# Two halves of the batches for the last block's experts and the second layer behind them

## The chip, the cores and the metric
One core of one Trainium2 chip, everything in fp32. The metric is device time in microseconds of one execution.

## The reference
Two layers on x of 8 batches, 256 tokens and 128 features, each with an adaLN modulation (shift, scale and gate for each batch, from SiLU(c) times a 128 x 768 matrix):
```
layer 0  h = LN(x)*(1+scale)+shift
         q,k,v = conv4(silu(h W)), q and k normalized; gates a, b = sigmoid(h W)
         per head (16 of 8): S = a*S - a*b*(S k)k' + b*v k'; o = q S     (over 256 tokens)
         x += gate * (o Wo);  h = LN(x) modulated
         8 experts of 128 -> 512 -> 128 on every token, weighed by a softmax over the best two
         x += gate * (h + sum_e w_e * expert_e(h))
layer 1  h = LN(x) modulated; xi = conv4(h Win); A = h Wdec
         chunks of 64 tokens: decayed sums of xi by cumulated A, divided by their norm; Wout
         x += gate * that;  h = LN(x) modulated
         x += gate * (gelu(h Wx + b) Wc + b)    (Wx, Wc are products of 9 butterfly stages each)
```
With batches as one axis throughout, a batch never meets another one.

## The kernel before, in words
Features lie on the 128 partitions; a tile's columns are batch times token. The tokens are cut into five blocks (TWS, line 17: 32, 32, 64, 64, 64 tokens, so 256 columns in blocks 0 and 1 and 512 in 2 to 4). `ncols(w)` (line 65) is a block's columns, `tiles(w)` (line 77) how many 128-column tiles that is, and `mixed` (line 81) counts the expert mixes done.

Layer 0, per block: LN (`center` L585 and `variance` L594 on PE, `ln_square` L1110 and `ln_scale` L1119 on ScalarE, `ln` L1717 on DVE, `modulate` L1131 on ScalarE, one call for each of the 8 batches), projections, convolution, key products, `solve`, then `chunk` (L1811) for every 8 tokens: four DVE instructions that depend on the chunk before. POOL makes products of decays (`decay_products` L2151), normalized keys (`keys` L2173) and reads the state (`read_state` L2203). SP stores solved keys to HBM and spreads them over partitions (`spread_keys`, `spread_solved`, L497 and L511).

Experts: PE's work for a block is 32 slots (`slot`, L774). Slot s takes quarter q of expert e = s // 4: `first` (L743), one matmul of 128 hidden features over all columns into psF0 or psF1, and `second` (L755), a part of the expert before: for each tile of 128 columns four matmuls into psS0 or psS1. ScalarE applies SiLU from psF into `hid` (`hidden`, L1283), and DVE adds the weighed result into `acc` (`mix_expert`, L1838). `second` of an expert needs all four of its hidden tiles. The last expert's `second` runs in the first four slots of the next block. `experts_back` (L784) turns the sum, DVE and POOL add it to x (L1892, L2227).

Layer 1 runs once for 64 tokens (index v, 0 to 3), always at 512 columns: LN, `ssd_in` (L793), `ssd_decay` (L1914), `ssd_exp` on ScalarE, `ssd_mix` (L1947), `ssd_norm`, `ssd_out`, LN, `ffn_up` (four matmuls that alternate between X0 and X1, with a Gelu each), `ffn_down`, residual, store. What v needs is done after the block that holds its tokens, so layer 1 of v = 0 to 2 runs beside later experts; v = 3 comes behind all of them. There PE gets `fill` matmuls (L823), whose result nobody reads.

At the start, the 18 butterfly stages are folded into two weight matrices (`fold`, 0 to 8, on PE and ScalarE), from fold matrices that SP loads into a ring of 8.

The order of calls on each engine is written out by hand (PE from line 829, ScalarE 1335, DVE 1984, POOL 2244, SP 535). Every engine runs its list strictly in order and waits on semaphores; nothing overtakes. ScalarE loads a table whenever the next function is in another set (`table`, L1092).

Of the kernel before, what the change touches and what calls it, by code (L numbers as in the profile page):

```python
# [80 lines left out]
def mixed(w, e=0):  # L81

    return EXPERTS * sum(tiles(i) for i in range(w)) + (e * tiles(w) if e else 0)
# [16 lines left out]
def last_window(v):  # L100

    return [w for w in range(W) if v in finished(w)][0]


def ln_order():

    order = [("front", 0), ("front", 1), ("front", 2), ("moe", 0)]
    for r in range(W + 1):
        v = [v for v in finished(r - 1)] if r > 0 else []
        if v:  # L110
            order.append(("ssd", v[0]))
        if r + 3 < W:
            order.append(("front", r + 3))
        if r + 1 < W:
            order.append(("moe", r + 1))
        if v:
            order.append(("ffn", v[0]))
# [6 lines left out]
def program(nc, xT, mats, consts, cols, cT, wmod, wo_rep, rw2, rb2, be2, we1, we2, lower, w_exp,  # L124
            w_con, fold_mats, scratch, outT):
    ctx = ExitStack()
    with ctx:
# [286 lines left out]

        def rows(ap):

            return ap.rearrange("p (r t) -> p r t", t=HALF)
# [21 lines left out]
        def per_b(i, l=0, n=BW):  # L439

            return mod[:, 6 * l + i, :].unsqueeze(2).broadcast_to([P, NB, n])

        def ln_tile(key):
# [5 lines left out]
            if kind == "moe":  # L449
                return xw(i), bt(h2[i % 2][:, 0:ncols(i)]), ncols(i), (SB, CB, 0)  # L450
            return xv(i), bt(hS[:, :]), NB * BW, ((SA, CA, 1) if kind == "ssd" else (SB, CB, 1))
# [4 lines left out]
        bank = {"A": psA, "B": psB, "F0": psF[0], "F1": psF[1], "S0": psS[0], "S1": psS[1], "X0": X0, "X1": X1}  # L456

# [10 lines left out]
        def _(sp):  # L468
            def loads():

                off = 0
                for n in range(W):
# [3 lines left out]
                    if n == 0:  # L476
                        sp.dma_start(C[:, :, :], consts).then_inc(s_const_in, 16)
                        sp.dma_start(csil[:, :, :], cT).then_inc(s_mod_in, 16)
                        sp.dma_start(wm[:, :, :], wmod).then_inc(s_mod_in, 16)
                        sp.dma_start(col[:, :], cols).then_inc(s_col_in, 16)  # L480
                        sp.dma_start(M[:, :, :], mats).then_inc(s_mat_in, 16)
                sp.dma_start(wxT[:, :, :], w_exp).then_inc(s_fold_in, 16)
# [28 lines left out]
            def spread_solved(w):  # L511
# [5 lines left out]
                for i, h in enumerate(halves(w)):  # L517
                    if h > 1:
                        sp.wait_ge(s_prod_done, CPH * (h - 1))
                    elif h == 1:  # L520
                        sp.wait_ge(s_mod_mm, 1)
# [6 lines left out]
            def stored():  # L528
                sp.wait_ge(s_stored, 16 * NV)

            def store(v):
                sp.wait_ge(s_x4_done, v + 1)
                sp.dma_start(outT[:, v, :].rearrange("p (b t) -> p b t", b=NB), xv(v)).then_inc(s_stored, 16)

            loads()
            fold_load(8)
            fold_load(11)
            fold_load(9)
            fold_load(10)
# [1837 lines left out]
```

## Time and profile before

| | us |
|---|---|
| median of 2 runs | 568.98 (566.41 and 571.55) |
| the profiled execution, its own time | 566.26 |
| span of its trace, first to last instruction | 564.3 |
| mean granted TensorE clock | 0.942 of 2.4 GHz |

Busy times are of single engines and overlap. The end of a matmul is modelled, so a busy PE isn't PE at its peak; its pace is read from the starts. An fp32 matmul shows as two MATMUL instructions. In a timeline, the bracket at a row's end is the engine's idle time just before it and what ended it. The rows on which the prediction rests stand in a section of their own, below.

### The profile page before, as it was taken

The numbers are of one execution on the slowest core, as the hardware profiler recorded it, in microseconds if no ns is written. First come the engines' busy times: TensorE is split into PE (matmuls) and PEld (weight loads), VectorE is DVE, ScalarE is ACT, GpSimd is POOL, SyncE is SP. The second block draws the span as 40 slices with busy tenths as digits, with TensorE's granted clock in tenths as the row PEclk, the third lists the DMA queues.
The fourth block names the chain that finished last, engine by engine and source line by source line (L and its number), as shares of the span: only waits on it lengthen the run. The fifth ranks groups of instructions, "written<-read, shape, count | busy, mean of one in ns | idle before, by whom it ended". The sixth has DMA issues, their size and how long they took to land.

```text
span 564.3 us, 6530 instructions
## 1 busy us (share of the span) xinstructions
PE 462.9 (82%) x2110; PEld 314.2 (56%) x2110; DVE 376.6 (67%) x663; ACT 393.0 (70%) x661; POOL 193.3 (34%) x188
## 2 busy tenths in 40 slices
PE   5576676669977778799887998999999899987865
PEld 4465564357656555566655664677656576652321
DVE  1317858698979999799999778899522175110820
ACT  3788927775898567698853998765998856864243
POOL 0150871298108892038794101732002000011001
PEclk9989678877999999899997998999999999997989
DMA  7636537314080202720050044000000000000000
GB/s 201 238 123 157 163 90 303 85 55 114 23 187 1 83 12 74 165 46 1 20 150 0 1 114 96 20 2 0 1 1 20 0 2 1 0 17 3 1 0 19
DMA packets 35473, 36.49 MB, mean 65 GB/s; under 512 B 12904, under 2 KB 30832, under 8 KB 35184
## 3 DMA queue, kind: packets, MB, share of 16 engines
q1 hardware_dynamic: 35152, 31.88, 21.2%
q10 hardware_dynamic: 288, 4.19, 1.9%
q8 instruction: 17, 0.28, 0.2%
q14 instruction: 16, 0.13, 0.1%
HBM read 31.61 MB, written 3.28 MB: 62 GB/s over the span
## 4 chain that ended last, share of the span: by engine, by line
PE 34%; DVE 22%; ACT 15%; POOL 11%; issue 9%; DMA 2%; SPq 2%; POOLq 0%; DVEq 0%; ACTq 0%
PE psF L751 8%; PE psS L769 8%; PE psB L708 4%; DVE XX L1809 3%; DVE norm L1806 3%; DVE U L1826 3%; DVE T L1824 3%; ACT L1099 3%; DVE T L1828 3%; ACT L1097 3%; ACT hid L1291 2%; POOL G L2165 2%; PE psM L819 2%; PE psM L812 2%; ACT hS L1140 2%
## 5 line engine op out<-in xcount | busy, mean ns | idle before, releaser
L769 PEld LDWEIGHTS psS<-we2s,hid 128*128 128x128 f32 x1024 | 136.5, 196 | 61.1 <-issue 46.8
L751 PE MATMUL psF<-h,we1s 128*128 128x512 f32 (+1 forms) x320 | 140.7, 532 | 13.8 <-ACT hid L1291 12.1
L769 PE MATMUL psS<-we2s,hid 128*128 128x128 f32 x1024 | 138.9, 280 | 10.6 <-DVE acc L1847 5.4
L1291 ACT ACTIVATE hid<-psF,col 128x512 f32<-128x512 f32 (+1 forms) x160 | 93.2, 598 | 57.5 <-PE psF L751 56.7
L751 PEld LDWEIGHTS psF<-h,we1s 128*128 128x128 f32 x320 | 55.6, 201 | 41.3 <-ACT hid L1291 21.3
L2214 POOL TENSOR_TENSOR QS<-H,qn 128x512 f32<-128x512 f32 x32 | 44.8, 1414 | 95.2 <-DVE H L1834 86.0
L1847 DVE SCALAR_TENSOR_TENSOR acc<-psS,gate,acc 128x128 f32<-128x128 f32 x128 | 36.2, 339 | 33.7 <-PE psS L769 33.7
L1834 DVE TENSOR_TENSOR_SCAN H<-A,T 128x576 f32<-128x576 f32 x32 | 55.4, 1731 | 1.1
L1099 ACT ACT_TABLE_LOAD x41 | 52.6, 1283 | 0.7
L1824 DVE TENSOR_TENSOR T<-wrep,H 128x648 f32<-128x648 f32 x32 | 33.6, 1050 | 14.4 <-DMA wrep<-XX 13.9
L1826 DVE TENSOR_REDUCE U<-T 128x64 f32<-128x576 f32 x32 | 38.6, 1207 | 1.1
L1097 ACT ACT_TABLE_LOAD x30 | 38.5, 1283 | 0.5
L708 PE MATMUL psB<-QS,worep 128*128 128x256 f32 x128 | 32.2, 408 | 7.5 <-POOL QS L2214 6.9
L2236 POOL TENSOR_TENSOR x<-x,brS 128x512 f32<-128x512 f32 x4 | 5.9, 1464 | 90.7 <-DVE brS L1982 90.7
L2197 POOL TENSOR_TENSOR zb<-bg,kn 128x192 f32<-128x192 f32 (+10 forms) x35 | 32.4, 959 | 0.4
L708 PEld LDWEIGHTS psB<-QS,worep 128*128 128x128 f32 x128 | 25.7, 206 | 12.1 <-POOL QS L2214 7.6
L1777 DVE SCALAR_TENSOR_TENSOR zb<-p,col,zb 128x512 f32<-128x512 f32 (+1 forms) x45 | 25.5, 637 | 9.5 <-ACT zb L1195 9.5
L1828 DVE TENSOR_TENSOR T<-krep,U 128x512 f32<-128x512 f32 x32 | 30.6, 957 | 1.1
L590 PE MATMUL psA<-x,C 128*128 128x512 f32 (+3 forms) x36 | 18.9, 608 | 14.1 <-DMA C<-consts_dram 5.9
L2240 POOL TENSOR_TENSOR brS<-brS,mod 128x512 f32<-128x512 f32 x4 | 4.2, 1042 | 73.7 <-ACT brS L1333 73.7
L2165 POOL TENSOR_TENSOR G<-G,ag 128x64 f32<-128x64 f32 (+10 forms) x35 | 28.2, 807 | 2.4
L1117 ACT ACTIVATE sq<-psA 128x512 f32<-128x512 f32 (+3 forms) x18 | 9.8, 544 | 26.8 <-PE psA L590 26.8
(195 smaller groups left out, 764.8 us busy)
## 6 DMA issues: line engine op xcount, KB each, us to landing
wrep<-scratch_dram SPq DMA_DIRECT2D x64, 144.0 KB, 3.5
krep<-scratch_dram SPq DMA_DIRECT2D x64, 128.0 KB, 3.0
hid<-fold_mats_dram SPq DMA_DIRECT2D x22, 256.0 KB, 4.4
we1s<-we_dram ACTq DMA_DIRECT2D x1, 2048.0 KB, 8.0
we2s<-we_dram ACTq DMA_DIRECT2D x1, 2048.0 KB, 12.5
wrep<-XX SPq DMA_DIRECT2D x8, 144.0 KB, 3.4
outT_dram<-x SPq DMA_DIRECT2D x4, 256.0 KB, 2.6
scratch_dram<-XX SPq DMA_DIRECT2D x3, 288.0 KB, 2.1
```

What stands on the lines that cost most here:

```text
L708: last = mm(psB[:, at:at + HC], worep[:, e, :], QS[:, e, :], start=(e == 0), stop=(e == DH - 1))
L751: mm(bank[name][:, 0:ncols(w)], we1s[:, e, k * P:(k + 1) * P], h2[w % 2][:, 0:ncols(w)], start=True, stop=True).then_inc(s_hid_mm, 1)
L769: last = mm(bank[name][:, t * P:(t + 1) * P], hid[n % 2][:, k, t * P:(t + 1) * P], we2s[:, e, k, :], start=(k == 0), stop=(k == HT - 1))
L1097: nc.scalar.preload_act_table_set(LN_EXP)
L1099: nc.scalar.preload_act_table(kind)
L1291: nc.scalar.activation(hid[x_ % 2][:, k, 0:c], psF[n % 2][:, 0:c], ACT.Silu, bias=pc("be1", HT * e + k)).then_inc(s_hid_done, 1)
L1824: v_.tensor_tensor(T9[:, :, :, :], wv, prev.unsqueeze(3).broadcast_to([P, DH + 1, NB, C9]), ALU.mult).then_inc(s_prod_done, 1)
L1826: v_.tensor_reduce(U[:, :, :], T9[:, :, :, 1:].rearrange("p e b i -> p b i e"), AX.X, ALU.add).then_inc(s_u_delta, 1)
L1828: v_.tensor_tensor(T9[:, 0:DH, :, 1:], kv, U[:, :, :].unsqueeze(1).broadcast_to([P, DH, NB, CH]), ALU.mult).then_inc(s_outer_done, 1)
L1834: v_.tensor_tensor_scan(H[g % NH_][:, 0:DH, :, :].rearrange("p e b i -> p (e b i)"), A9[g % NA][:, :, :, :].rearrange("p e b i -> p (e b i)"),
L2165: g_.tensor_tensor(Gw(n, j)[:, :, 1:], Gw(n, j + 1), a[:, :, j + 1:j + 2].broadcast_to([P, bc, CH - 1 - j]), ALU.mult).then_inc(s_g_done, 1)
L2214: g_.tensor_tensor(o, H[g % NH_][:, 0:DH, :, 1:], q, ALU.mult).then_inc(s_qs_done, 1)
```

## The change
1. A unit of expert work is now an entry of MP (block, first batch, last batch), a unit of layer 1 an entry of VP. All entries hold 8 batches but the last block's, which is two entries of 4 batches: 256 columns for each operation. NM is 6 (for 5 blocks), NQ 5 (for 4). Every helper of the experts, the router and layer 1 takes its columns and batches from there.
2. In the two halves, two hidden tiles of 256 columns share a bank (`hidden_bank`), and ScalarE waits until both are in it.
3. The state update at the end of `ssd_mix` is left out for the last 64 tokens, where nobody reads it.
4. Modulation in two parts: shift and scale of layer 0's first LN from the first 256 columns of wmod, at once; the other ten matmuls into X1, from a later transfer. Loads are reordered for it, and the expert weights (two transfers of 2 MB, issued by ScalarE) are issued behind `projected(0, 3)` instead of `projected(2, 1)`.
5. The written order of all five lists is new. Around the start and the end by much (below), between them mostly by one or two places.

```
+MP = [(w, 0, NB) for w in range(W - 1)] + [(W - 1, 0, NB // 2), (W - 1, NB // 2, NB)]
+VP = [(v, 0, NB) for v in range(NV - 1)] + [(NV - 1, 0, NB // 2), (NV - 1, NB // 2, NB)]
+        def hidden_bank(w, n):
+            if w < NM - 2:
+                return n % 2, 0, n + 1
+            return n // 2 % 2, n % 2 * mcols(w), n // 2 * 2 + 2
...
             def first(w, e, k):
                 n = HT * (EXPERTS * w + e) + k
-                name = f"F{n % 2}"
+                i, at, whole = hidden_bank(w, n)
+                name, c = f"F{i}", mcols(w)
...
-                free(name)
-                mm(bank[name][:, 0:ncols(w)], we1s[:, e, k * P:(k + 1) * P], h2[w % 2][:, 0:ncols(w)], start=True,
+                if at == 0:
+                    free(name)
+                mm(bank[name][:, at:at + c], we1s[:, e, k * P:(k + 1) * P], h2[w % 2][:, 0:c], start=True,
                    stop=True).then_inc(s_hid_mm, 1)
-                read[name] = s_hid_done, n + 1
+                read[name] = s_hid_done, whole
...
             def hidden(w, e, k):
-                act.wait_ge(s_hid_mm, n + 1)
+                i, at, whole = hidden_bank(w, n)
+                act.wait_ge(s_hid_mm, whole)
...
-                nc.scalar.activation(hid[x_ % 2][:, k, 0:c], psF[n % 2][:, 0:c], ACT.Silu,
+                nc.scalar.activation(hid[x_ % 2][:, k, 0:c], psF[i][:, at:at + c], ACT.Silu,
```
Start, the loads and PE (the same first calls, `-` before and `+` after, each list in its order):
```
-  x0, C, csil, wm (all 768 KB), col, M, x1 to x4, w_exp, w_con, 8 fold matrices
+  x0, C, csil, col, wm (first 128 KB), M, wm (rest, two transfers), x1 to x4, w_exp, w_con, 8 fold matrices
-PE  center(f0) variance(f0) modulation project(0,0..4) fold(0) square_sums(0) center(f1) fold(1)
-    variance(f1) fold(2) key_products(0,0..3) center(f2) project(1,0) fold(3) project(1,1) fold(4)
-    fold(5) project(1,2..4) variance(f2) square_sums(1) fold(6) fold(7) key_products(1,0) fold(8)
-    key_products(1,1)
+PE  center(f0) first_modulation variance(f0) project(0,0..4) center(f1) modulation square_sums(0)
+    variance(f1) fold(0) fold(1) key_products(0,0..3) project(1,0) center(f2) fold(2) project(1,1)
+    fold(3) project(1,2) project(1,3) variance(f2) project(1,4) fold(4) square_sums(1) fold(5..7)
+    key_products(1,0) fold(8) key_products(1,1)
```
ScalarE now does `projected(1, 4)` ahead of `ln_scale(f2)`; DVE does `carry_hf(1)`, `convolve(0)` ahead of the rest of the modulation; POOL does `keys(1)` ahead of `read_state(0, 0)`; SP does `spread_keys(0)` ahead of the fold matrices behind the eighth.

End, PE and ScalarE (ssd3, ffn3 the first half, ssd4, ffn4 the second; moe5 the LN of the second expert half):
```
+PE  slot(4,*) with center/variance(ssd2, moe5, ffn2), ssd_in/out(2), router(5), logits(5) among them
+    ffn_up(2,0..1) gate_rows(5) slot(5,0..1) ffn_up(2,2) slot(5,2) ffn_up(2,3) ffn_down(2) slot(5,3)
+    fill(16) slot(5,4) experts_back(4) router_bias(5) slot(5,5..7) center(ssd3) slot(5,8) variance(ssd3)
+    slot(5,9..11) ssd_in(3) slot(5,12..15) fill(1) slot(5,16..22) ssd_out(3) slot(5,23) center(ffn3)
+    variance(ffn3) slot(5,24..31) fill(10) slot(6,0..2) experts_back(5) fill(21) ffn_up(3,0) ffn_up(3,1)
+    center(ssd4) ffn_up(3,2) variance(ssd4) fill(17) ffn_up(3,3) ffn_down(3) ssd_in(4) fill x11
+    ssd_out(4) center(ffn4) variance(ffn4) fill x2 ffn_up(4,0..3) ffn_down(4) fill x4
+ACT hidden(5,0,*) to (5,7,*), with ln_square(ssd3) behind (1,2), ln_scale(ssd3) (1,3), modulate(ssd3) (2,0),
+    ssd_in(3) (2,3), ssd_exp(3) (3,3), ssd_norm(3) (4,3), ln_square and ln_scale(ffn3) (5,3)
+    modulate(ffn3) ffn_act(3,0) ffn_act(3,1) ln_square(ssd4) ffn_act(3,2) ln_scale(ssd4) ffn_act(3,3)
+    modulate(ssd4) ffn_out(3) ssd_in(4) ssd_exp(4) ssd_norm(4) ln(ffn4) ffn_act(4,0..3) ffn_out(4)
```
Before, the last block's slots and the tail behind it were: slot(4,0) to slot(4,31) and slot(5,0..3) with layer 1 of v = 2 among them, then experts_back(4), LN, ssd_in(3), 13 fills, ssd_out(3), LN, ffn_up, ffn_down(3).

## Rows read from the trace of the kernel before
**Rows 1.** The page's part 1: busy us (share of the span) xinstructions of each engine
```profile
PE 462.9 (82%) x2110; PEld 314.2 (56%) x2110; DVE 376.6 (67%) x663; ACT 393.0 (70%) x661; POOL 193.3 (34%) x188
```

**Rows 2.** Busy time by stretch: length, PE, PEld, DVE, ACT, POOL, PEclk, DMA, GB/s
```profile
360.00:414.80 54.80, 53.69 (x271) 37.29 (x270) 42.76 (x72) 40.62 (x67) 15.15 (x12) 1.00 0.00 1
414.80:506.70 91.90, 85.41 (x424) 55.59 (x423) 31.06 (x86) 68.77 (x103) 8.20 (x7) 1.00 0.02 4
506.70:564.30 57.60, 39.93 (x80) 15.29 (x80) 18.07 (x34) 19.85 (x37) 5.87 (x5) 0.90 0.04 10
```

**Rows 3.** Timeline of the tail: start us, us, engine line op tiles xcount
```profile
506.71 1.13 DVE L1847 SCALAR_TENSOR_TENSOR acc<-psS,gate,acc 128x128 f32<-128x128 f32 x4 [2.60 <-PE psS L769]
...
511.79 1.61 PE L590 MATMUL psA<-x,C 128*128 128x512 f32 x2 [2.38 <-POOL x L2232]
...
523.86 1.22 DVE L1917 TENSOR_TENSOR_SCAN ssdb<-segm,ssdb 128x512 f32<-128x512 f32 x1 [5.59 <-ACT ssdb L1301]
...
536.64 0.63 ACT L1317 ACTIVATE ssdb<-ssdb 128x512 f32<-128x512 f32 x1 [4.78 <-DVE ssdb L1964]
...
550.41 4.04 PE L812 MATMUL psM<-hS,wx 128*128 128x512 f32 x8 [1.52 <-ACT hS L1140]
...
558.12 0.69 ACT L1333 ACTIVATE brS<-psM,dbias 128x512 f32<-128x512 f32 x1 [2.93 <-PE psM L819]
```

**Rows 4.** Groups by form (DVE's from its own list): busy us, mean ns | idle before
```profile
L1291 ACT ACTIVATE hid<-psF,col 128x512 f32<-128x512 f32 x96 | 64.3, 684 | 37.7 <-PE psF L751 37.1
...
L1291 ACT ACTIVATE hid<-psF,col 128x256 f32<-128x256 f32 x64 | 28.8, 468 | 19.8 <-PE psF L751 19.6
...
L2232 POOL TENSOR_TENSOR x<-x,brS 128x512 f32<-128x512 f32 x3 | 3.8, 1266 | 0.2
...
L2232 POOL TENSOR_TENSOR x<-x,brS 128x256 f32<-128x256 f32 x2 | 1.5, 730 | 0.2
...
L1731 DVE TENSOR_TENSOR hS<-psA,sq 128x512 f32<-128x512 f32 x8 | 5.5, 683 | 32.8 <-ACT sq L1129 32.8
...
L1731 DVE TENSOR_TENSOR h<-psA,sq 128x256 f32<-128x256 f32 x2 | 0.8, 416 | 1.1 <-ACT sq L1129 1.1
```

**Rows 5.** Timeline: ScalarE's read of two 256-column tiles; two slots' starts on PE
```profile
118.55 0.84 ACT L1291 ACTIVATE hid<-psF,col 128x256 f32<-128x256 f32 x2
...
452.89 1.02 PE L751 MATMUL psF<-h,we1s 128*128 128x512 f32 x2
...
454.64 1.02 PE L751 MATMUL psF<-h,we1s 128*128 128x512 f32 x2
```

**Rows 6.** Timeline: ScalarE's visit to the Ln/Exp table and PE's wait behind it
```profile
461.66 1.28 ACT L1097 ACT_TABLE_LOAD   x1
...
462.95 0.62 ACT L1306 ACTIVATE EE<-EE 128x504 f32<-128x504 f32 x1
...
466.03 1.26 ACT L1291 ACTIVATE hid<-psF,col 128x512 f32<-128x512 f32 x2
...
466.77 1.13 PE L751 MATMUL psF<-h,we1s 128*128 128x512 f32 x2 [1.46 <-ACT hid L1291]
```

**Rows 7.** Timeline of the start: first modulate, block 1's gate and decay products, chunks
```profile
16.16 2.55 ACT L1140 ACTIVATE hf<-hf,mod 128x33 f32<-128x33 f32 x8 [4.89 <-DVE hf L1731]
...
56.89 0.47 ACT L1181 ACTIVATE bg<-psS,hab 128x256 f32<-128x256 f32 x1
...
58.05 0.32 POOL L2160 TENSOR_SCALAR na<-ag 128x32 f32<-128x32 f32 x1 [18.45 <-issue]
...
58.86 0.83 DVE L1824 TENSOR_TENSOR T<-wrep,H 128x648 f32<-128x648 f32 x1 [2.57 <-DMA wrep<-XX]
...
84.97 0.69 DVE L1790 TENSOR_TENSOR G<-psS,G 128x160 f32<-128x160 f32 x3 [2.86 <-PE psS L647]
...
105.55 0.83 DVE L1824 TENSOR_TENSOR T<-wrep,H 128x648 f32<-128x648 f32 x1 [5.01 <-DMA wrep<-XX]
```

**Rows 8.** DMA issues: engine, op, xcount, KB, median us to landing
```profile
we2s<-we_dram ACTq DMA_DIRECT2D x1, 2048.0 KB, 12.5
```

More of the change, by code:

```diff
@@ L78, in tiles, with mcols, mat, mtiles @@
     return ncols(w) // P
-def mixed(w, e=0):
-    return EXPERTS * sum(tiles(i) for i in range(w)) + (e * tiles(w) if e else 0)
+MP = [(w, 0, NB) for w in range(W - 1)] + [(W - 1, 0, NB // 2), (W - 1, NB // 2, NB)]
+NM = len(MP)
+def mcols(u):
+    w, b0, b1 = MP[u]
+    return (b1 - b0) * TWS[w]
+def mat(u):
+    w, b0, _ = MP[u]
+    return b0 * TWS[w]
+def mtiles(u):
+    return mcols(u) // P
+def mixed(u, e=0):
+    return EXPERTS * sum(mtiles(i) for i in range(u)) + (e * mtiles(u) if e else 0)
 def nrows(w):
@@ L558, in _ @@
             spread_solved(4)
-            for i in range(0, 4):
+            for i in range(0, 5):
                 store(i)
@@ L765, in second @@
                     read[name] = s_acc_done, mixed(w, e + 1)
-                for t in range(tiles(w)):
+                for t in range(mtiles(w)):
                     if int(t / per) == q:
@@ L848, in _ @@
-            for i in range(2, 5):
-                project(1, i)
-            variance(("front", 2))
             square_sums(1)
-            fold(6)
-            fold(7)
+            for i in range(5, 8):
+                fold(i)
             key_products(1, 0)
@@ L948, in _ @@
+            center(("ssd", 0))
+            slot(2, 7)
+            slot(2, 8)
+            variance(("ssd", 0))
+            slot(2, 9)
+            slot(2, 10)
+            square_sums(4)
+            slot(2, 11)
+            attn_out(4)
+            slot(2, 12)
+            slot(2, 13)
+            ssd_in(0)
+            for s in range(14, 18):
                 slot(2, s)
-            gate_rows(2)
-            for s in range(3, 7):
+            key_products(4, 0)
+            key_products(4, 1)
@@ new lines, in _ @@
+            hidden(4, 6, 0)
+            hidden(4, 6, 1)
+            routed(5)
+            hidden(4, 6, 2)
+            hidden(4, 6, 3)
+            ln_square(("ffn", 2))
+            ln_scale(("ffn", 2))
+            modulate(("ffn", 2))
+            route_exp(5)
+            for i in range(0, 4):
+                hidden(4, 7, i)
+            ffn_act(2, 0)
+            gate_rows(5)
+            ffn_act(2, 1)
+            ffn_act(2, 2)
+            hidden(5, 0, 0)
+            ffn_act(2, 3)
+            hidden(5, 0, 1)
@@ L1843, in mix_expert @@
                 dve.wait_ge(s_eo_mm, n + 1)
-                for t in range(tiles(w)):
+                for t in range(mtiles(w)):
                     if e > 0:
```

1372 lines of the change are left out of this document (764 added, 608 removed).

## The prediction
> **What bounds the kernel now.** Read the page's busy line first: PE 82% and no engine full [rows 1], so one must read by stage. The table by stretch [rows 2] is the second view. From 360 to 414.8 PE is busy 53.7 of 54.8 us, from 414.8 (the last block's first expert) to 506.7 it is 85.4 of 91.9 with ScalarE at 68.8: PE is the bound there, with ScalarE behind it. From 506.7 to the end nothing is full: DVE 18.1, ScalarE 19.9 and POOL 5.9 of 57.6 us, and part of PE's 39.9 is L827, the filler. That is a chain in which each engine waits for the last. The timeline of the tail [rows 3] names its joints. The forms at 512 and 256 columns [rows 4] give the price of half an operation, the PE rows of one slot and one ScalarE pair [rows 5] the pace of an expert, a row with a wait [rows 6] what a visit to another ScalarE table costs PE, and the start's timeline [rows 7] what the edits ahead of the first block touch. The last is the weight load [rows 8].
>
> **The tail.** At present: last expert mixed and turned, residual, 506.71 to 511.79 (5.1 us); LN, modulate, input projections to 523.86 (12.1); decay and mix on DVE to 536.64 (12.8); norm, output projection, residual, LN and modulate to 550.41 (13.8); FFN to 558.12 (7.7); bias, two POOL operations and the store to 564.3 (6.2): 57.6 us [rows 2, 3]. In the new kernel only the second half of the batches goes through this behind the experts, with 256 columns (four batches, so four modulate calls for eight). At 256 an operation costs 0.468 for 0.684 on ScalarE, 0.416 for 0.683 on DVE, 0.730 for 1.266 on POOL [rows 4]: 0.68, 0.61 and 0.58. The TensorE operations go with columns, 0.43 for 0.86 [rows 5], and the modulate calls with batches. Scans have no row at 256; their price lies between half and all of 512, and I take half, since DVE's two forms differ by 0.267 us, which says that most of an operation is columns. The six parts become 3.1, 6.4, 7.4, 8.2, 4.3 and 4.9 (its store does not shrink): 34.3 us, 23.3 less. With all scans at full price it would be 2.4 more (four of 0.6).
> The first half's FFN lies in the same tail. Its four Gelus are split by the second half's LN on ScalarE, in the order Gelu, Gelu, square, Gelu, LN, Gelu, modulate: one more table load (1.28) ahead of the Ln, and one with a Gelu ahead of modulate. Half of that lies under PE and DVE. The projection of the second half also waits until the first half's FFN result is copied out of X0. I take 2.7 us together, bounds 1 and 6. Tail: 23.3 - 2.7 = 20.6 us less.
>
> **The expert stretch.** The matmul columns are the same, and a slot keeps its 1.75 us in two halves (452.89 to 454.64, [rows 5]). What is added:
> 1. Work that left the tail: the first half's two centers, two variances, two input and one output projection, seven at 0.43 = 3 us. Its FFN stays behind the experts.
> 2. A hole for each expert. ScalarE reads a pair of hidden tiles only when both are in the bank. From the start of an expert's last first-layer matmul it takes 0.43 + 0.17 until its columns are out, 0.84 for two reads [rows 5], and some 0.2 for the next weight load: 1.64 us. PE has 0.86 of its own until it needs them (the next expert's first matmul, 0.43, and this one). At 512 columns it has 2.6 us, and there is no hole. 0.78 for 16 expert halves is 12.5 us. At 7 of the 16 borders the new order puts needed work (LN, projections, FFN), which covers some 4.5. Left: 8 us; bounds 3 and 12.5. Fillers stand at three more borders and cost about what they cover.
> 3. ScalarE's visits to the Ln/Exp table. One now lasts from 461.66 to 466.03 and makes PE wait 1.46 us [rows 6]. Counted in the order, ScalarE changes its table 87 times for 78; between the last block's first hidden tile and its last it is 22 for 17, and two were moved ahead of the first tile. That is some 3 more visits, each with 1.46: 4 us. ScalarE also reads 64 tiles at 0.42 (half a pair, [rows 5]) for 32 at 0.63 (half of the 1.26 in [rows 6]), 7 us more work on an engine that had 23 us free; it shows only through the hole and the visits. Bounds 0 and 15 for both.
> Sum: 3 + 8 + 4 = 15 us more. The end as a whole: 20.6 - 15 = 5.6 us less.
>
> The Trainium skill (VectorE: DVE Perf Modes, section on the TRN2 errata) says that each SBUF operation pays a fixed extra and asks for tiles of at least 512 elements, which speaks against this change. The trace agrees with the first half: twice 0.416 is 0.149 more than 0.683 [rows 4]. It costs only where DVE or ScalarE is full; in the tail's chain the shorter operation is what counts, so the sum stays.
>
> **The start.** The modulation is cut in two: the shift and scale that the first block needs come from a first transfer of 128 KB instead of 768, which also no longer stands ahead of the columns, and ten of twelve small matmuls and most of DVE's chain follow behind. Modulate of the first block starts at 16.16 [rows 7]. New: csil's Silu at 7, two matmuls, then variance, Ln, Exp and DVE; some 11. 5 us earlier, bounds 3 and 6.
> Two folds fewer stand ahead of block 1's third projection, the LN of block 2 (two table loads, Ln and Exp, 3.9 us) no longer stands ahead of block 1's second gate activation at 56.89, and POOL does its keys ahead of reading the first state. POOL starts block 1's decay products at 58.05 [rows 7]; this could be 10 us earlier. DVE has the four chunks of block 0 ahead of the coupling either way (19 us from 58.86), so of this only its waits for key products can go, 2.86 in the row shown and a like one before it. I take 4 of them: 9 us earlier at block 1's first chunk, bounds 4 and 11.5.
> From there to 360 the order on every engine is also changed in many single places, by one or two calls each; no row tells the worth of those. I bound them by 5 either way, take nothing, and carry 7 of the 9 to the end, since some is lost where a mix of DVE and PE waits absorbs it. The halves need no work here.
>
> **Sum.** 7 + 5.6 = 12.6 us less than the profiled execution's own 566.26 (span 564.3 and 2 around it): 553.7. The median of the two runs, 568.98, is 2.7 above it. So 556 for the median.
>
> **Rivals.**
> A. The holes and visits take all that the tail gives. For it: ScalarE is at 75% in the stretch [rows 2], and its order is strict. Against: seven borders are covered. The stretch grows by 20.6, only the start is left: 566.3 - 7 + 2.7 = 562.
> B. The start does not gain. The 4 MB of expert weights, now issued behind block 0's first gate activation instead of behind block 2's second projection, run beside the fold matrices; the second of the two took 12.5 us to land [rows 8]. PE's order is strict, so a late fold matrix holds up the key products behind it. Then 7 goes: 563. Against: maps for the first three folds are issued ahead of the weights.
> C. Slower: ScalarE becomes the bound of the expert halves. If every one of the 3 visits costs its whole 4.4 us (461.66 to 466.03), no hole is covered (12.5) and the 7 us of extra reads come on top, the stretch grows by 3 + 12.5 + 13 + 7 = 35.5 for a tail 20.6 shorter: 15 slower, less the start's 7, so 8 above 569: 577. It decides from the point where ScalarE is busy over 90% of the stretch. For it: work of 68.8 + 7 + 8 (three visits' six loads) + some 8 (the small operations that the first half and the split LN bring) = 92 in 107 us, 86%. Against: PE's waits are only 6.5 us now at 75%.
> The Trainium skill (ScalarE: Activation LUTs, section on what a table load costs) adds a drain of 1.38 us to each load. Nine more loads would by that take 24 us of ScalarE, which would speak for C. The trace does not show it: a load starts at 461.66 and the next activation at 462.95 [rows 6].
>
> **How the numbers follow.** Forecast 0.52, A 0.24, B 0.14, C 0.10. The predicted time is 556. With the start at its best (4.5 more) and holes and visits at the low bounds (7 more) it is 544; with A and B together 569. The range, 544 to 570, leaves out C and the far ends. A measurement of this kernel can tell about 2% from no change; that is 557.6 and 580.4. The forecast's own spread reaches over 557.6: of its 0.52 I give 0.42 to faster, and 0.08 of the other cases (a better middle): faster 0.50, same 0.42, slower 0.08.
>
> **What would show it.** Modulate of the first block at 11; block 1's first chunk (L1824 with a wait for wrep) at 97 for 105.5; the last expert's last matmul about 8 later than 506.7, and 37 us from there to the end. PE idle of about 0.8 ahead of second-layer matmuls, put down to ScalarE's hidden tiles, in the halves. ScalarE at 80 to 88% there. Wrong would be: a stretch longer by over 20 us, PE waits for DMA at the folds, a tail over 42, or a granted clock of 1.2 instead of 2.4 GHz in the halves.

## The result, and the profile after

The changed kernel takes 575.19 us (median of 11 runs, 571.24 to 576.4) beside 566.36 for the kernel before (10 runs): 1.019 times as long, interval 1.015 to 1.024. The forecast of 556 (range 544 to 570) was wrong. The profiled execution took 578.45 us, 3.3 above the median; its span is 576.6, 12.3 more than before's 564.3.

Part 1 of its page answers to [rows 1]. PE is busy 13.3 us more and ScalarE 24.3:
```profile
PE 476.2 (83%) x2210; PEld 334.7 (58%) x2210; DVE 383.8 (67%) x699; ACT 417.3 (72%) x731; POOL 190.6 (33%) x193
```
The table by stretch answers to [rows 2]. The stretches end where the work does: the first begins with `logits(3)` on PE, the second with the last block's first expert slot, the third where the last expert's last matmul is done:
```profile
core 0: us, PE busy (x) PEld busy (x) DVE busy (x) ACT busy (x) POOL busy (x), PEclk, DMA share, GB/s
320.03:415.14 95.11, 88.58 (x432) 59.52 (x431) 71.49 (x130) 69.81 (x112) 22.71 (x17) 0.98 0.15 35
415.14:533.06 117.92, 99.63 (x507) 72.99 (x505) 41.32 (x117) 91.38 (x167) 10.26 (x10) 0.96 0.02 5
533.06:576.60 43.54, 34.32 (x89) 18.17 (x88) 10.34 (x28) 23.66 (x41) 4.70 (x7) 0.88 0.03 6
```
Before, `logits(3)` began at 326.62, the last block's slots at 414.8, and the last matmul ended at 506.7. So the time moved like this (before, then after): up to `logits(3)` 326.6 to 320.0; from there to the last block 88.2 to 95.1; the last block's experts 91.9 to 117.9; the tail 57.6 to 43.5. In sum -6.6 + 6.9 + 26.0 - 14.1 = 12.2. In the last block's experts PE's idle time, length less busy, grows from 6.5 to 18.3 us.

The start came as forecast. ScalarE's first modulate (the forecast said 11, before 16.16 [rows 7]) and DVE's first chunk of block 1 (97, before 105.55):
```profile
10.11 2.24 ACT L1282 ACTIVATE hf<-hf,mod 128x33 f32<-128x33 f32 x7 [0.50 <-DVE hf L1912]
97.43 0.83 DVE L2010 TENSOR_TENSOR T<-wrep,H 128x648 f32<-128x648 f32 x1 [0.63 <-DMA wrep<-XX]
```
PE waits once for a fold matrix there, which it did not do before. The forecast had named such a wait as a sign of being wrong, but the first chunk behind it is no later than forecast:
```profile
45.96 2.09 PE L732 MATMUL psM<-ssdb,hid 128*128 128x129 f32 x8 [2.38 <-DMA hid<-fold_mats_dram]
```
In the last block's experts ("the stretch"), PE stands for long at ScalarE's visits to another table, and what follows two of these waits runs slowly. Of the timeline of PE:
```profile
455.31 1.05 PE L832 MATMUL psS<-we2s,hid 128*128 128x128 f32 x8
456.20 0.60 PE L814 MATMUL psF<-h,we1s 128*128 128x256 f32 x2
459.96 1.22 PE L814 MATMUL psF<-h,we1s 128*128 128x256 f32 x2 [3.16 <-ACT hid L1434]
...
477.60 1.98 PE L879 MATMUL psM<-hS,wx 128*128 128x512 f32 x4 [2.85 <-ACT hS L1282]
...
502.94 1.00 PE L860 MATMUL psM<-hS,M 128*128 128x256 f32 x2 [2.06 <-ACT hS L1282]
503.74 1.06 PE L863 MATMUL psM<-hS,M 128*128 128x256 f32 x2
504.59 1.06 PE L814 MATMUL psF<-h,we1s 128*128 128x256 f32 x2
505.45 1.62 PE L832 MATMUL psS<-we2s,hid 128*128 128x128 f32 x8
```
The same matmul (L814, two rows) lasts 0.60 ahead of the first wait and 1.06 behind the last: half the pace, the 1.2 GHz level. Not every long wait does this: behind the one of 2.85 us at 477.60, two matmuls of 512 columns take 1.98, full pace. In the tail ScalarE loads tables one by one (its timeline; before, a single load at 514.05 served all Ln and Exp of the tail):
```profile
553.88 1.28 ACT L1465 ACT_TABLE_LOAD   x1
...
559.29 0.38 ACT L1256 ACTIVATE sq<-psA 128x256 f32<-128x256 f32 x1 [3.70 <-PE psA L644]
559.69 1.28 ACT L1266 ACT_TABLE_LOAD   x1
560.98 0.47 ACT L1266 ACTIVATE sq<-psB,eps 128x256 f32<-128x256 f32 x1
561.48 1.28 ACT L1268 ACT_TABLE_LOAD   x1
562.77 0.42 ACT L1268 ACTIVATE sq<-sq 128x256 f32<-128x256 f32 x1
563.67 1.43 ACT L1282 ACTIVATE hS<-hS,mod 128x64 f32<-128x64 f32 x4 [0.49 <-DVE hS L1912]
```

### The profile page after: what moved, and what is told of

Read it like the earlier page. It is cut to its first block, busy times and chain, and to the rows that moved or that the text cites. A ratio compares the mean times of both kernels' runs of the same rounds, so it can differ in the third digit from the quotient of the medians.

```text
span 576.6 us, 6915 instructions
## 1 busy us (share of the span) xinstructions
PE 476.2 (83%) x2210; PEld 334.7 (58%) x2210; DVE 383.8 (67%) x699; ACT 417.3 (72%) x731; POOL 190.6 (33%) x193
## 4 chain that ended last, share of the span: by engine, by line
PE 29%; ACT 22%; DVE 14%; POOL 9%; issue 8%; DMA 1%; SPq 1%; DVEq 0%; POOLq 0%; ACTq 0%
PE psF L814 7%; PE psS L832 7%; ACT hid L1434 4%; ACT L1238 3%; PE psF L894 3%; ACT L1236 3%; POOL QS L2432 3%; ACT hS L1282 2%; PE psB L769 2%; DVE norm L1992 2%; DVE XX L1995 2%; DVE U L2012 2%; PE psA L644 2%; DVE T L2010 1%; PE psM L879 1%
## 5 line engine op out<-in xcount | busy, mean ns | idle before, releaser
L814 PE MATMUL psF<-h,we1s 128*128 128x256 f32 (+1 forms) x384 | 145.8, 475 | 14.3 <-ACT hid L1434 12.0
L1434 ACT ACTIVATE hid<-psF,col 128x256 f32<-128x256 f32 (+1 forms) x192 | 98.5, 541 | 57.3 <-PE psF L814 56.2
L814 PEld LDWEIGHTS psF<-h,we1s 128*128 128x128 f32 x384 | 68.5, 200 | 52.0 <-issue 27.3
L2432 POOL TENSOR_TENSOR QS<-H,qn 128x512 f32<-128x512 f32 x32 | 48.2, 1527 | 86.6 <-DVE H L2020 73.0
L2033 DVE SCALAR_TENSOR_TENSOR acc<-psS,gate,acc 128x128 f32<-128x128 f32 x128 | 36.9, 341 | 42.3 <-PE psS L832 37.7
L1236 ACT ACT_TABLE_LOAD x33 | 42.3, 1283 | 0.6
L2458 POOL TENSOR_TENSOR x<-x,brS 128x512 f32<-128x512 f32 (+1 forms) x5 | 6.0, 1206 | 106.1 <-DVE brS L2181 106.1
L769 PEld LDWEIGHTS psB<-QS,worep 128*128 128x128 f32 x128 | 26.9, 214 | 12.2 <-POOL QS L2432 8.0
L644 PE MATMUL psA<-x,C 128*128 128x512 f32 (+3 forms) x42 | 21.1, 588 | 14.0 <-DMA C<-consts_dram 5.6
L2415 POOL TENSOR_TENSOR zb<-bg,kn 128x192 f32<-128x192 f32 (+10 forms) x35 | 30.0, 888 | 0.4
L2464 POOL TENSOR_TENSOR brS<-brS,mod 128x512 f32<-128x512 f32 (+1 forms) x5 | 4.4, 871 | 75.3 <-ACT brS L1481 75.3
L1912 DVE TENSOR_TENSOR hS<-psA,sq 128x512 f32<-128x512 f32 (+1 forms) x10 | 5.8, 578 | 30.0 <-ACT sq L1268 30.0
L879 PE MATMUL psM<-hS,wx 128*128 128x512 f32 (+1 forms) x40 | 18.8, 578 | 7.6 <-ACT hS L1282 6.5
```

The source lines that it names most:

```text
L644: mm(psA[:, 0:k], cst("center"), src, start=True, stop=True).then_inc(s_ln_c, 1)
L769: last = mm(psB[:, at:at + HC], worep[:, e, :], QS[:, e, :], start=(e == 0), stop=(e == DH - 1))
L814: mm(bank[name][:, at:at + c], we1s[:, e, k * P:(k + 1) * P], h2[w % 2][:, 0:c], start=True, stop=True).then_inc(s_hid_mm, 1)
L1236: nc.scalar.preload_act_table_set(LN_EXP)
L1434: nc.scalar.activation(hid[x_ % 2][:, k, 0:c], psF[i][:, at:at + c], ACT.Silu, bias=pc("be1", HT * e + k)).then_inc(s_hid_done, 1)
L2033: v_.scalar_tensor_tensor(acc[w % 2][:, t, :], psS[n % 2][:, t * P:(t + 1) * P], gate[w % 2][:, t, e:e + 1], acc[w % 2][:, t, :], ALU.mult ...
```

## The experiments

`logits(3)` begins between 313.8 and 321.3 in the fifteen traces with the new start (326.6 in the one of before), while the time from there to the last expert matmul is 180.05 before and 180.16, 180.15, 180.16 and 180.13 in the four kernels with before's order there (e2, e5, e9, e10). So three numbers are read for each: the median of the runs, the time from `logits(3)` to the end of the last expert matmul (L, 180.05 before, 213.03 after), and the tail behind it (T, 57.6 and 43.5). L and T are from one trace each. Where an experiment names no other kernel, "for" gives the changed kernel's number.

### 1. The start alone: e2_start_only
```
-MP = [(w, 0, NB) for w in range(W - 1)] + [(W - 1, 0, NB // 2), (W - 1, NB // 2, NB)]
+MP = [(w, 0, NB) for w in range(W)]        # VP and hidden_bank alike; lists: changed order to slot(2,31), then before's
```


> All units whole (8 batches, 512 columns) as before, with the changed kernel's order of every list up to the third block's last expert slot, and the order of before from there on. Theory: the start's gain lives on its own and the halves are what costs: block 1's first chunk near 97.4 as in the changed kernel, the end as before, 7 us below the kernel before (559 for 566). Rival: the gain of the start is lost in the middle whatever follows (565 to 567).

559.13 (12 runs) beside 566.72 for before in the same round, 0.991, interval 0.987 to 0.996. L 180.16, T 58.3. The start is worth 7.6, and nothing of it is lost in L when the rest is as before. Which of its edits (modulation, loads, the five orders) gives how much was not taken apart.

### 2. The order of the middle: e12_start_middle
```
 PE, ScalarE, DVE, POOL, SP: units whole, the changed order up to slot(4,0), then before's (in e2: up to slot(3,0))
```


> Everything whole, with the changed kernel's order of every list up to the last block's first expert slot, and the order of before from there on; the kernel with the start alone keeps the changed order only up to the third block's end. The two differ by the order of the block between (block 3's expert slots, layer 1 of the tokens 64 to 127, the second LN of layer 1). Theory (the order of the middle, which the prediction took at nothing with bounds of 5 either way, costs the changed kernel 4.4 us: from logits(3) to the last block's first slot its trace has 95.1 us, of which 2.5 is work that stood behind, for 88.3): 4 us above the kernel with the start alone, 563. Rival (the middle costs only beside the halves): 559.

564.11, 5.0 above e2; L 185.24 for 180.16. The middle's order alone costs 5.1 us. So the halves, with the last block's new order that goes with them, have 213.03 - 185.24 = 27.8 of L, and give 58.5 - 43.5 = 15 of T back.

### 3. The tail's tables: e1_gelu_table
```
             def ffn_act(q, k):
+                table(ACT.Gelu)
                 if k == 0:
-                    table(ACT.Gelu)
```


> After the change, the last 64 tokens' LN of the second half stands between the first half's Gelus, and the code asks for the Gelu table only at the first of the four. So in the trace the tables of the tail are loaded one by one: 5 loads from 545.85 to 561.48 (Exp, Ln, Exp, Ln, Exp) where one joint Ln/Exp load would do. Here the Gelu table is asked for at each of the four. Theory: of these loads the one at 550.77 hides under DVE, those at 553.88 and 561.48 (1.28 each) stand on the chain, and that at 559.69 costs what variance doesn't cover (about 0.8): 3.3 us less than the changed kernel (so about 572 for 575), and one load in their place. Rival: the tail is paced by DVE, PE and POOL there and the loads cost nothing: within 1 us of the changed kernel.

572.65 (6 runs) for 575.19, L 213.08 as it was, T 39.9 for 43.5. The kernel's record of the loaded table (`held`) said Ln/Exp while a load that the record didn't know of (540.12, L1475) had brought Gelu back for `ffn_act(3, 3)`; so each later Ln and Exp brought one of its own. With the edit:
```profile
560.51 0.38 ACT L1256 ACTIVATE sq<-psA 128x256 f32<-128x256 f32 x1 [4.97 <-PE psA L644]
561.68 0.47 ACT L1266 ACTIVATE sq<-psB,eps 128x256 f32<-128x256 f32 x1 [0.79 <-PE psB L653]
562.19 0.42 ACT L1268 ACTIVATE sq<-sq 128x256 f32<-128x256 f32 x1
563.10 1.43 ACT L1282 ACTIVATE hS<-hS,mod 128x64 f32<-128x64 f32 x4 [0.49 <-DVE hS L1912]
```
The size is as expected, the terms are not. From the square to modulate it is 2.59 for 4.38, so the two loads at 559.69 and 561.48 cost 1.8. That at 553.88 cost nothing: the output projection behind it came no earlier (1.22 later in this trace, like the rows ahead of it), since PE was in its fillers until then. The other 1.8 are PE's, in the last FFN, first of the changed kernel and then of this one:
```profile
565.16 3.98 PE L879 MATMUL psM<-hS,wx 128*128 128x256 f32 x8 [3.02 <-ACT hS L1282]
568.93 3.19 PE L887 MATMUL psM<-ssdb,wc 128*128 128x256 f32 x8
571.96 3.60 PE L894 MATMUL psF<-we1s,C 128*128 128x512 f32 x8
```
```profile
564.58 1.13 PE L879 MATMUL psM<-hS,wx 128*128 128x256 f32 x4 [1.22 <-ACT hS L1282]
566.46 1.10 PE L879 MATMUL psM<-hS,wx 128*128 128x256 f32 x4 [0.75 <-ACT ssdb L1475]
567.70 1.99 PE L887 MATMUL psM<-ssdb,wc 128*128 128x256 f32 x8
569.53 3.60 PE L894 MATMUL psF<-we1s,C 128*128 128x512 f32 x8
```
4.95 us for 6.80 up to the fillers behind (L894): behind the wait of 3.02 the matmuls run at half pace, behind the one of 1.22 they don't. The Trainium skill (ScalarE: Activation LUTs, section on table sets as the hidden batching unit) has it that Ln followed by Exp needs one load if the joint set is taken; the two traces show both sides of it.

### 4. The clock behind the waits: e4_fill_waits
```
+            def fill_x(i):
+                free("X1")
+                mm(X1, cst("ident"), we1s[:, 0, :], start=True, stop=True)
 PE: fill_x(0) ahead of slot(4,20), 3 ahead of slot(4,24), 3 ahead of ffn_up(2,0), 2 ahead of ssd_in(3)
```


> The changed kernel with nine filler matmuls (512 columns, result read by nobody, into X1, which is free there) where PE waits longest in the last block: one ahead of slot(4,20), three ahead of slot(4,24), three ahead of ffn_up(2,0), two ahead of ssd_in(3). In the trace the matmuls behind the waits of 3.16 and 2.06 us run at half pace (L814 1.06 for 0.60 and L832 1.92 for 1.05), at 1.2 GHz for 2.4, for some 6 and 4 us. Theory: these waits cost their own length and the slow matmuls behind them, about 5 us; with the fillers the granted clock stays at 1.00 from 440 to 530 and the time falls by 3 to 5 (571 for 575), with all waits as long as before. Rival: the low clock is beside ScalarE's chain, which sets the pace there: within 1 us, or slower where a filler ends behind its wait.

573.45 (4 runs), L 208.14: 4.9 less in the trace; the median, 1.7 less, has too few runs to show more. Of the 4.9, only 3.8 lie where the fillers stand. The other 1.1 lie ahead of the last block: the variance matmul that takes 2.07 us at 366.65 in the changed kernel, and the one behind it, also at half pace, run at full pace here (1.12 at 367.91), under the same calls. The traces of the changed kernel, e1, e3, e7 and e11 have this slow pair, those of e4, e8, e13 and e14 don't; why was not found. The windows of the changed kernel and of this one, PEclk being the third column from the right:
```profile
440.00:485.00 45.00, 34.85 (x170) 25.35 (x170) 21.26 (x54) 35.38 (x69) 1.27 (x1) 0.92 0.00 1
485.00:530.00 45.00, 39.49 (x206) 29.93 (x206) 14.11 (x43) 34.28 (x62) 4.37 (x5) 0.96 0.03 7
```
```profile
440.00:485.00 45.00, 40.92 (x189) 26.61 (x188) 22.00 (x58) 37.44 (x71) 1.26 (x1) 1.00 0.00 1
485.00:530.00 45.00, 40.57 (x222) 30.48 (x220) 14.26 (x42) 35.58 (x67) 4.37 (x5) 1.00 0.03 7
```
Work that nobody reads shortens the stretch: PE is idle less because fillers stand in the waits, and the slow matmuls behind them are gone.

### 5. The banks of the hidden tiles: e3_unpaired
```
         def hidden_bank(w, n):
-            if w < NM - 2: ...
-            return n // 2 % 2, n % 2 * mcols(w), n // 2 * 2 + 2
+            return n % 2, 0, n + 1
```


> In the halves each hidden tile of 256 columns gets a bank of its own turn (psF0, psF1 in turn) and ScalarE reads it as soon as it is there, for pairs in one bank. The logits of the second half and their routing stand one place earlier, which the shorter run-ahead needs. Theory (the hole at each expert's border is what stretches the experts): first tile's read starts 0.43 earlier, so a hole of 0.78 becomes 0.35; for some 12 uncovered borders 5 us less than the changed kernel (570 for 575). Rival (the stretch is longer by ScalarE's long visits to other tables, with PE far ahead or behind by whole tiles): the run-ahead falls from four tiles to two and the waits at visits grow: the same or up to 8 us more (575 to 583).

604.72 (4 runs), 29.5 us slower than the changed kernel, L 243.4. The theory failed, and the rival holds in kind, but was set far too low (8 at most). With one tile of 256 columns in a bank, two tiles are only half as much work ahead as two of 512. A visit to another table then shows almost whole, with the slow matmuls behind it:
```profile
444.08 1.22 PE L812 MATMUL psF<-h,we1s 128*128 128x256 f32 x2 [5.09 <-ACT hid L1498]
445.10 1.92 PE L830 MATMUL psS<-we2s,hid 128*128 128x128 f32 x8
```
Pairs in a bank were the right choice. Less work ready ahead of ScalarE makes its visits dearer.

### 6. The price of a visit: e6_detours_512 and e7_detours_256
```
+            def detour():
+                table(LN_EXP)
+                table(ACT.Silu)
```


> The kernel with the start alone and whole experts, with four empty detours of ScalarE between hidden tiles of the last block: the table for Ln and Exp is loaded and then the one for SiLU again (2.56 us each, nothing computed), ahead of hidden(4,3,1), (4,3,3), (4,6,0) and (4,6,2). Theory: at 512 columns two full banks lie ahead of ScalarE, a tile leaves it 1.06 us idle, so a detour of 2.56 makes PE wait 0 to 0.3: the last expert's last matmul at most 1 us later in all. Rival (a detour costs its length wherever it stands): 5 to 10 us later.

L 181.70, 1.5 more than e2's 180.16: 0.39 for a detour of 2.56, somewhat over the theory's limit of 1 for all four, and far below the rival's 5 to 10.

> The changed kernel with the same four empty detours of ScalarE, ahead of hidden(4,3,2), (4,4,1), (5,5,2) and (5,6,2), in the halves. Theory (at 256 columns a pair of tiles comes free only when both are read, and the next expert's second layer is due 0.86 us behind its last tile): each detour makes PE wait 0.8 to 2.5 us, and the last expert's last matmul comes 4 to 9 us later than in the changed kernel. Rival (the loss of the halves is in the added work and the two long visits alone): at most 1 us later, as at 512 columns.

L 218.74 for 213.03: 5.7 more, 1.43 each. Two of the four on ScalarE (each is a load at L1236 and one at L1238), and what they did on PE:
```profile
440.63 1.28 ACT L1236 ACT_TABLE_LOAD   x1
441.92 1.28 ACT L1238 ACT_TABLE_LOAD   x1
...
446.23 1.28 ACT L1236 ACT_TABLE_LOAD   x1
447.52 1.28 ACT L1238 ACT_TABLE_LOAD   x1
448.81 1.20 ACT L1438 ACTIVATE hid<-psF,col 128x256 f32<-128x256 f32 x3
```
```profile
444.11 1.16 PE L832 MATMUL psS<-we2s,hid 128*128 128x128 f32 x8 [2.03 <-ACT hid L1438]
...
449.34 1.00 PE L814 MATMUL psF<-h,we1s 128*128 128x256 f32 x2 [1.88 <-ACT hid L1438]
450.13 2.01 PE L832 MATMUL psS<-we2s,hid 128*128 128x128 f32 x8
```
The same detour costs nearly four times as much beside operations of 256 columns. Part of that is pace: the second-layer matmuls at 450.13 take 2.01 us, for 1.05 at full pace. The four places are not the same ones in the two kernels, so the factor is rough.

### 7. The experts' halves alone: e11_experts_halves
```
 Behind slot(6,2) and experts_back(5): both halves of layer 1, in turn, as in e5 below. Among the experts: none of them.
```


> The changed kernel's experts in halves of 256 columns, but layer 1 of the last 64 tokens not among them: both its halves run behind all experts, as in the kernel with whole experts and layer 1 in halves (556.8), and with its tail. So it differs from that one by the expert halves alone. In the changed kernel the stretch from the last block's first expert to its last matmul is 117.9 us for 91.9 with whole experts. Theory (the width is what costs: more work, pairs in a bank and a ScalarE whose every visit to another table makes PE wait, and the slower clock behind it): the stretch is still 106 to 110 and the time 568 to 572. Rival (layer 1 among the experts is what costs, its matmuls and table visits, not the width): the stretch is 94 to 98 and the time 558 to 561.

579.1 (4 runs). The stretch is 110.9 us, 0.9 above the theory's range, and L 205.90; the time is above either range, since both theories left out the middle's 5.1. Beside e12 (185.24) the halves of the experts cost 20.7, of which 2.6 are three fillers. Layer 1 of the first half, put among them, costs 7.1 more (213.03) and takes 12.8 from the tail (56.3 to 43.5). That part of the change pays; the halves of the experts, which it needs, cost more than it brings. Where nothing but experts runs, the hole of the forecast is seen by itself:
```profile
492.75 1.16 PE L832 MATMUL psS<-we2s,hid 128*128 128x128 f32 x8 [0.50 <-ACT hid L1500]
493.75 1.03 PE L814 MATMUL psF<-h,we1s 128*128 128x256 f32 x4
494.61 1.05 PE L832 MATMUL psS<-we2s,hid 128*128 128x128 f32 x8
495.50 1.03 PE L814 MATMUL psF<-h,we1s 128*128 128x256 f32 x4
497.03 1.16 PE L832 MATMUL psS<-we2s,hid 128*128 128x128 f32 x8 [0.50 <-ACT hid L1500]
```
An expert half comes every 4.28 us (492.75 to 497.03) for 3.50 of work: 0.78 of hole, just what was worked out. Only 0.50 of it stands as idle in the bracket; a table of waits alone would have shown it too small by a third. In the changed kernel four borders show it at 0.67 to 0.76 by their starts (behind 467.20, 495.23, 514.22 and 525.21), one has 1.4 (the second layer at 428.33), and three have 0.3 to 0.4; the others are filled, or lie in a visit. That is 5.5 us at eight borders. The first of them, where 0.87 of matmuls stand for 1.52:
```profile
467.20 1.03 PE L814 MATMUL psF<-h,we1s 128*128 128x256 f32 x4
468.72 1.16 PE L832 MATMUL psS<-we2s,hid 128*128 128x128 f32 x8 [0.50 <-ACT hid L1434]
```
A filler at a border does not come for free: with one in it, a border takes 2.22 us (from 489.30) and 2.92 (from 508.66), for 1.52 here, since the filler itself waits for ScalarE to empty its bank (0.23 and 0.93 us).

### 8. Three matmuls ahead of a half's use: e13_second_later and e14_all_mended
```
             def second(w, e, q):
-                if q == 0:
+                lag = int(w >= NM - 2)
+                if q == lag:
...
-                    if int(t / per) == q:
+                    if max(int(t / per), lag) == q:
```


> The changed kernel, in which the second-layer matmuls of an expert half stand one slot later (the first tile of 128 columns in slot 1 of the next expert for slot 0), so that PE has three first-layer matmuls of its own (1.29 us) instead of two (0.86) between an expert's last hidden tile and its use. Theory (a hole at each border of two expert halves: the quiet experts of the kernel with halves and nothing among them come every 4.28 us, 3.50 of work and 0.78 of hole, the 0.78 of the prediction): the hole falls to 0.35, at 9 to 16 borders, so the stretch is 4 to 7 us shorter and the time 569 to 571 for 575. Rival (the extra 0.78 is the banks' turn, not the wait for the last tile): the next pair's bank is late instead and nothing is gained: 574 to 576.

569.67 (10 runs) for 575.19, L 207.74: 5.3 less, by one slot of order. T is 40.7 in its trace, which this edit does not reach either. The theory's range holds. As in e4, 1.1 of it lie ahead of the last block, where this edit reaches nothing, so 4.2 are its own. They are not all holes: from 455 to 515 us the granted clock is 0.94, for 0.91 in the changed kernel. So the number of open borders can't be read from 4.2 / 0.43.

> The changed kernel with both earlier edits: the Gelu table asked for at each Gelu (tail 3.6 shorter in its trace) and the nine fillers in PE's longest waits (stretch 3.8 shorter). Theory: the two lie in different stages and add: 7 us below the changed kernel, 568, with a span of 569. Rival: one absorbs the other, 571 or more.

568.74 (10 runs), L 208.15 and T 38.2: both edits add up. T is 1.7 less than in e1: up to the output projection it is 21.9 us at a clock of 1.00 for 23.6 at 0.93. That is not the fillers' doing, as e14 below has them too and T 39.9. The clock in the tail differs from trace to trace: with the changed kernel's own tail T is 43.5 at 0.88 in its trace, 42.3 at 0.92 in e4's and 40.7 at 0.96 in e13's.

> The changed kernel with three edits together: the Gelu table asked for at each Gelu, nine fillers in PE's longest waits, and the second-layer matmuls of the halves one slot later. Theory: the third adds its 4 to 7 to the other two's 6.5: 562 to 565, still above the kernel with the start alone and everything whole (559), since the halves' own work, visits and the middle's order stay. Rival: the halves pay once they are mended: 558 or less.

566.91 (10 runs), L 206.28, T 39.9, above the theory's 562 to 565 and far above the rival's 558. Beside e8 the third edit takes 1.9 from L, and not 4.2: holes and slow clock were partly the same microseconds. Mended in three places, the changed kernel is where the kernel before is (1.001, interval 0.998 to 1.005), and 8 above the start alone. The halves of the experts don't pay.

### 9. Halves only where they stand behind the experts: e5_layer1_halves, e10_early_tables, e9_tail_tuned
```
+MP = [(w, 0, NB) for w in range(W)]
+VP = [(v, 0, NB) for v in range(NV - 1)] + [(NV - 1, 0, NB // 2), (NV - 1, NB // 2, NB)]
 each engine: ... first half, second half, first half, second half ... of each step
```


> The start of the change, all experts whole at 512 columns, and only layer 1 of the last 64 tokens in two halves of the batches, both behind the experts, each engine taking first half, second half in turn (16 fillers while DVE decays and mixes both). Theory (the change's gain lies in the shorter operations of the tail, its loss in the experts' halves, and the two can be had apart): the first half's chain is 5.1 for turning and residual, then 31.2 (6.4, 7.4, 8.2, 4.3 and 4.9), and the second follows some 9 us behind, by what DVE does for it (8.2) and a little more: a tail of 45 for 58.3 in the kernel with the start alone, so 546 for its 559.1. Rival: the chain of the second half meets the first on every engine, DVE's two decays and mixes run one behind the other at the fixed cost of small operations, and PE's two banks X0 and X1 keep the FFNs apart: the tail is as long as before (57 to 60), 559.

556.76, T 56.5: 1.8 less than e2's 58.3 for 13 expected. The rival was nearly right: the second half stood behind the first in psA (its centers waited 1.23 and 1.56 us) and in X0 (0.66 at 547.24, behind the first half's whole FFN).

> The kernel with the start alone, everything whole, and only the two tables of the tail asked for earlier (Ln/Exp ahead of the square of the last layer 1's first LN, Gelu ahead of its second modulate). Theory: 0.8 and 0.5 us of the loads of 1.28 leave the chain: 1.3 us less, 558 for 559.1; so the better part of what the kernel with halves and banks of their own gains is the halves'. Rival: the whole gain is in the tables: 556 or less.

558.9, T 58.7: nothing gained, for 1.3 expected. At 512 columns Ln waited 0.86 us for the variance behind its load anyway, and Gelu waits 1.28 us for PE's first projection where the load had stood.

```
 e9, beside e5:  center/variance of the last unit into psS0/psS1;  its ffn_up into psF0/psF1, ffn_down into X1
                 experts_residual(4): two halves on POOL;  table(LN_EXP), table(ACT.Gelu) ahead of their users
```


> The kernel with whole experts and layer 1 of the last 64 tokens in halves behind them, with what its trace showed in the tail taken away: the second half has PSUM banks of its own in the LNs (psS0, psS1; before, its center waited 1.23 and 1.56 us for the first half's) and in the FFN (psF0, psF1, and X1 for the sum; before, its first projection waited for the first half's result, 547.24 for 541.27), POOL adds the experts' result half by half (PE waited 2.38 for both), and the tables for Ln/Exp and Gelu are loaded ahead of the square and of the second modulate, where ScalarE is idle. Theory (in the tail the halves only pay where the second does not stand behind the first in a bank or a list): 1.1 from POOL, 0.8 and 1.3 from the tables, about 2 from the LN and 4.5 from the FFN, less what is counted twice: 8 us below, a tail of 48 to 49 for 56.5, 549 for 556.8. Rival: DVE's 16 us for both halves and the serial joints set the tail whatever the banks: 554 or more.

551.69 (6 runs), 0.976 of before, interval 0.971 to 0.982; T 50.0, 6.4 less than in e5 for 8 expected. Which of its four edits gives how much was not taken apart. With banks of their own the halves stand less in each other's way: ScalarE's square of the second half (from psS) no longer waits for the first, and its Gelus read psF while the first half's sum is still to be made:
```profile
502.48 0.42 ACT L1309 ACTIVATE sq<-sq 128x256 f32<-128x256 f32 x1
502.80 0.37 ACT L1296 ACTIVATE sq<-psS 128x256 f32<-128x256 f32 x1
503.39 1.43 ACT L1323 ACTIVATE hS<-hS,mod 128x64 f32<-128x64 f32 x4 [0.22 <-DVE hS L1957]
...
536.39 0.47 ACT L1516 ACTIVATE ssdb<-psF,ubias 128x256 f32<-128x256 f32 x1 [0.44 <-PE psF L894]
```
This is the version to keep: the change's start, before's middle, whole experts, and halves in the tail alone. It is faster than both kernels.

## Why the prediction was wrong, step by step

The steps that failed are the middle (at nothing), the visits (three new ones priced, the old ones not), the clock (at nothing), and with it the tail. The start, the moved work and the size of one hole were right.

- **The start: right.** 9 us at block 1's first chunk (measured 8.1), 7 carried (6.6 at `logits(3)`, 7.6 in e2's median). The traces are one each, and the first chunk lies between 94.6 and 100.2 in the fifteen with the new start, so the closeness is partly luck; the median of 12 runs is the firmer number. Rival B falls, though a wait for a fold matrix (2.38) did come.
- **The middle, taken at nothing with bounds of 5: mis-sized.** It costs 5.1, just past the bound. In the changed order the first LN of layer 1 (tokens 64 to 127) and `attn_out(6)` stand six or seven slots later in PE's list, and the LN's center and variance stand side by side, with no slots between them. From 361 us to the last block, e12's trace has seven waits of PE of 0.45 to 1.2 us (361.26, 363.07, 382.98, 388.23, 395.79, 399.11 and 410.04), where before has three of 0.5 to 0.6. Which single call costs most was not tried.
- **The expert stretch, 15: measured 27.8 by e12's comparison.** Its terms:
  - Moved work, 3: right. By columns PE has two more pairs of center and variance, two input and one output projection, 3.0 us. The second half's own LN, router, logits and bias add no columns, as the first half has only its half of them. Not in the sum were three fillers of 0.86 and a half `experts_back` (0.2): 2.8 more.
  - The hole, 8: the mechanism and the 0.78 were right (e11), the sum was too high: 5.5 at eight borders. But "fillers cost about what they cover" failed: two of the three lengthen their border by 0.7 and 1.4 us (section 7).
  - The visits, 4: this step failed most. A price of 1.46 was taken for three new visits and nothing for the some eight that were there (17 table changes). But visits that cost 0.39 at 512 (e6) cost 1.43 at 256 (e7), the old ones too. An estimate from these two: 8 x 1.04 + 3 x 1.43 = 12.6, slow matmuls behind them included. The remainder agrees as far as it can: 27.8 - 5.8 (work and fillers) - 5.5 (holes) - 3.8 (clock) - 1.1 (the slow pair at 366.65) = 11.6, for visits and for the waits for DVE and POOL. It can't be split sharply: visits, holes and clock share microseconds (e14).
  - The clock, nothing: 3.8 here (e4). The forecast named a clock of 1.2 GHz as a thing that would prove it wrong, but gave it no price. The Trainium skill (TensorE: Matmul & The Clock Gate, section on oscillation in real kernels) warns that waits between bursts of matmuls can take the clock down; this trace agrees at the waits of 3.16 and 2.06 us, and shows full pace behind one of 2.85.
- **The tail, 37: measured 43.5.** The shorter operations did about what was worked out: with the tables mended and at a clock of 1.00, T is 38.2 (e8). Of the miss, 1.8 are loads that the order Gelu, LN, Gelu brings by way of `held` (the forecast had counted two loads and hid half), and 3.5 are the clock: 1.8 in the last FFN (e1) and 1.7 ahead of the output projection (e8 beside e1). The second part comes and goes between traces of the same code.
- **The base.** The forecast added 2.7 for a median of 568.98 from two runs; over 10 runs it is 566.36. That hid 2.6 of the miss, and the profiled run of the changed kernel, 3.3 above its median, shows more of it than the median does.
- Together, in the profiled executions: 553.7 forecast + 0.4 (start) + 5.1 + 12.8 + 6.5 = 578.5; the profiled run took 578.45. This must come out, as the terms are differences of the same traces; it shows that no stage is left out, and not that a cause is right.
- **The range.** Its low end was mis-added: holes and visits at their low bounds are 9 us less (8 to 3, 4 to 0), and not 7. Its upper end left out that the tail, the middle and the stretch could all miss at once.
- **Signs.** All four signs of being wrong came: a stretch 26 longer (over 20), a wait for DMA at a fold, a tail over 42, and a clock of 1.2 GHz in parts of the halves. ScalarE stands at 78% there, for 80 to 88.
- **Rivals.** A (the halves eat the tail, 562) names where it went but not how much. C gave 577 and came nearest, by luck: its stretch grows by 35.5 for 27.8, it has nothing for the middle and the tail's miss, and its condition did not hold, as ScalarE is busy 91.4 of 117.9 us, 78%, and not over 90. An engine need not be full to set the pace; it is enough that its long pieces exceed what lies ready on the other side.

## What to carry to other kernels

Where banks hold a fixed number of operations, cutting an operation in half also halves the work that lies ready ahead of the next engine. Every long piece of that engine then costs more, though no sum of busy time shows it: price the visits already there, not only those added. Cut where the chain is serial (the tail), give each half banks of its own, and leave whole what runs at full engines. Where a hand-written record says which table is loaded, every use has to tell it.

## What the runs showed of the hardware that I had not expected

- Nine filler matmuls (7.7 us of work) in PE's longest waits made the stretch 3.8 us shorter: the granted clock went from 0.92 and 0.96 to 1.00. But a wait of 2.85 us left it at full pace, where one of 2.06 did not.
- Tables loaded one by one put Ln and Exp into different sets: five loads of 1.28 from 545.85 to 561.48 where one does.
- From `logits(3)` to the last expert matmul five kernels agree within 0.11 us; the executions of one kernel differ by up to 12 us (560.4 to 572.8 for before). Much of that spread lies ahead of it, in the part with the transfers (`logits(3)` begins between 313.8 and 321.3 with the same start), and some in the clock of the tail; its cause was not looked for.
